# A one-core decoder layer: a four-slot ring for turned probabilities, context rows in a free buffer, value scaling in four parts, and idle accumulator banks for the first batch

## The chip, the core and the metric

The kernel runs on one core of a Trainium2 chip. The metric is the time of one execution on the device in microseconds (us). TensorE (PE) multiplies matrices into eight PSUM banks, VectorE (DVE) and ScalarE (ACT) empty the banks and do the element work, GpSimd (POOL) does part of the element work, and SyncE (SP) issues the DMAs, all on one queue. The engines meet only through semaphores.

## The reference, cut to what matters

`x` is 4 batches x 512 rows x 512 columns in float32. The layer adds three blocks to it, each behind a layer norm:

```python
q = (x @ Wq + bq).reshape(B, S, 16, 128)      # 16 heads
k = x @ Wk + bk ; v = x @ Wv + bv             # one key and one value head for all
attn = softmax(q k^T / sqrt(128)) ; out = (attn v) @ Wo + bo
...
attention = softmax((ctx Wq'^T + bq') (ctx Wk'^T + bk')^T)   # ctx: 4 x 512 x 256
x = x + einsum('bln,bmn->blm', layernorm(x), attention)
...
x = x + FFN(layernorm(x))     # 4-bit weights with scales, gate and up 512 -> 4096, tanh gelu, down
```

## The kernel before

Every product is done with operands that are split in a high and a low half (`mm3`, lines 199 to 201: high x high, low x high, high x low), so one 128x512 product over 128 rows is three matmuls.

The program has two stages. The first is the attention stage: `batches` runs over the batches, each in 17 **slots** `s` = 0 to 16 of four **steps** `j` = 0 to 3 (the last batch has three more slots). A slot is a pipeline over heads: in slot `s` PE computes the queries of head `s` (steps 2 and 3), the scores of head `s-1` (one 128-row tile in each step), the product of probabilities and values of head `s-3` (steps 0 and 1, `attend`), and the output projection of head `s-4` (`project`, one tile in each step). Head 16 stands for the scores of the cross attention. The slots of one batch run on into the next, so the first slots of a batch hold the last heads of the batch before. Each engine has its own `slot` function with the same steps; the order within an engine is the order in which these functions write the instructions out. The middle batches are one loop, with its seam at slot 14. The second stage is the feed-forward stage (`substeps`), which the change doesn't touch.

The life of one score tile: PE writes it to bank 4 or 5 (`scores`); DVE takes the maximum (`minus_max`, L1131); ACT takes the exponential into `prob`, which has two slots (`exponentials`, L966); DVE inverts the sum (L1118, L1120); ACT writes the high 16-bit half to `prob16` (`split_hi`, L976) and DVE the low one (`split_lo`, L1125); SP turns both by a transposing DMA into `turned16` (`turn_probabilities`, L595); PE uses them in `attend`. The buffer `prob16` has two slots, so `split_hi` of tile `j` waits until the DMA of the tile two steps earlier has landed:

```python
if j > 1:
    act.wait_ge(p_turned[j - 2], turn_count(b, h))
elif h or not (isinstance(b, int) and b == 0):
    act.wait_ge(p_turned[j + 2], turn_count(b, h - 1))
```

PE's `scores` of a tile waits until the exponential two tiles earlier has read the bank, and ACT and DVE work through their steps in order, so a wait on ACT delays all that stands behind it there: exponentials, `q_hi`, `at_hi`, weight copies.

Once per batch there are **items** (`item`, `item_hi_part`, `item_lo_part`; `ITEM_AT` and `EVICT_AT` say in which slot and step): four transposes of the normed rows (`LN1`, in slot 16 of the batch before), the keys (`KEY`) and the values (`VALT`), two transposes of the context (`CTX`, `CTX+1`) and the two cross-attention projections (`XQ`, `XK`). An item is written by PE into a bank of `ITEM_BANK` and emptied by ACT (high half) and DVE (low half, counted in `item_lo`). Before the change LN1, KEY and VALT use bank 7, which the queries use too, and CTX to XK use bank 6, which `attend` uses too; so the next item in the same bank waits for `item_lo` of the one before (for CTX+1 it is L781, for LN1 L762). The values are scaled and split on DVE in step 2 and 3 of slot 1 (`values_scale`, `values_split`) and turned by a DMA into `v16` (L633) in step 0 of slot 2; `attend` of head 0 in slot 3 needs them. The context rows have a buffer of their own, `ctx_sb`, loaded during the batch before. In the first batch the scales of the feed-forward weights are prepared in between (`prepare_rows` on DVE after slot 0, `prepare_scales` on POOL in slot 1, transposes on PE after slot 2, copies on ACT in slot 3), in banks 0 to 2, which `project` uses from slot 4 on.

In the last batch the slots 8 to 14 also unpack the first feed-forward weights: SP then issues a load of scale columns and one more transposing DMA in step 1 of each slot, ahead of the probabilities' (`load_columns`, `turn_codes`).

## Time and profile before

| | us |
|---|---|
| median of 3 runs | 1926.47 |
| the three runs | 1924.2, 1926.47, 1931.36 |
| the profiled execution's own time | 1929.77 |
| its span, first to last instruction | 1928.0 |
| mean granted TensorE clock | 0.996 of full |
| PE busy | 1854.2 (96%) |
| DVE busy | 1227.6 (64%) |
| ACT busy | 792.7 (41%) |
| POOL busy | 329.3 (17%) |

The profile's chain of work that ended last lies on PE's matmuls in the feed-forward stage. The busy share of an engine is a mean over both stages; the questions of this change lie in the attention stage, the first 890 us or so, and there in the waits of PE and in what the engine waited for.

### The profile page before, as it was taken

What the parts mean: (1) busy time and instruction counts of PE and PEld (TensorE: products, weight loads), DVE (VectorE), ACT (ScalarE), POOL (GpSimd) and SP (SyncE); (2) the same over time, 40 slices, a digit from 0 to 9 for tenths busy, and PEclk for the clock granted to TensorE, in tenths of its full rate; (3) what the DMA queues carried; (4) which work ended last, traced back from release to release, by engine and by line L of the source; (5) the groups of instructions that cost most, each with busy time, mean ns of one, the idle gap of its engine ahead of it and who ended that gap; (6) DMA issues with size and microseconds to landing.
All of it is one profiled execution on the core that took longest, in us unless ns stands there. A gap on an engine that the chain in (4) does not pass through costs nothing.

```text
span 1928.0 us, 25931 instructions
## 1 busy us (share of the span) xinstructions
PE 1854.2 (96%) x8256; PEld 1152.3 (60%) x8256; DVE 1227.6 (64%) x2510; ACT 792.7 (41%) x1499; POOL 329.3 (17%) x310
## 2 busy tenths in 40 slices
PE   5999989999999999988999999999999999999999
PEld 4766666666666666564655555555555555555555
DVE  6767887687867788776755555555555555555543
ACT  4766666565756667563322222222222222222221
POOL 2322122121322123221111111111111111111100
PEclk8999999999999999999999999999999999999999
DMA  6887678565866568872111121112111211121102
GB/s 130 162 151 143 121 144 169 131 128 110 174 133 127 119 137 158 128 127 63 55 42 52 50 62 36 49 49 65 33 51 49 63 37 50 50 59 41 49 19 87
DMA packets 449157, 173.66 MB, mean 90 GB/s; under 512 B 370985, under 2 KB 423977, under 8 KB 449065
## 3 DMA queue, kind: packets, MB, share of 16 engines
q1 hardware_dynamic: 449064, 172.57, 41.6%
q8 instruction: 42, 0.69, 0.1%
q14 instruction: 51, 0.41, 0.1%
HBM read 79.44 MB, written 4.98 MB: 44 GB/s over the span
## 4 chain that ended last, share of the span: by engine, by line
PE 53%; DVE 0%; issue 0%; ACT 0%
PE bank L199 18%; PE bank L201 17%; PE bank L200 17%; PE bank L400 0%; DVE x L1513 0%; DVE act_buf L1498 0%; DVE inter_lo L1506 0%; ACT inter_hi L1451 0%
## 5 line engine op out<-in xcount | busy, mean ns | idle before, releaser
L1441 ACT ACTIVATE act_buf<-bank,row_now 128x512 f32<-128x512 f32 x128 | 87.9, 687 | 477.0 <-PE bank L201 477.0
L1125 DVE SCALAR_TENSOR_TENSOR prob<-prob,rinv 128x512 f16<-128x512 f32 x272 | 224.5, 825 | 75.7 <-ACT prob L976 74.8
L976 ACT ACTIVATE prob<-prob,rinv 128x512 f16<-128x512 f32 x272 | 196.0, 720 | 133.3 <-DMA turned<-prob 82.7
L372 POOL TENSOR_TENSOR dq_w<-dq_turned,scale_cols 128x512 f32<-128x512 f16 x90 | 105.9, 1176 | 827.8 <-DMA dq_turned<-dq_codes 786.5
L966 ACT ACTIVATE prob<-bank,neg_max 128x512 f32<-128x512 f32 x272 | 185.9, 684 | 107.2 <-DVE neg_max L1131 102.3
L199 PE MATMUL bank<-wd_hi,inter_hi 128*128 128x512 f32 x512 | 224.6, 439 | 0.8 <-DVE x L1513 0.8
L1498 DVE SCALAR_TENSOR_TENSOR act_buf<-bank,row_now,act_buf 128x512 f32<-128x512 f32 x128 | 95.9, 750 | 189.7 <-PE bank L201 189.7
L1451 ACT ACTIVATE inter_hi<-act_buf 128x512 fp32r<-128x512 f32 x128 | 80.9, 632 | 303.6 <-DVE act_buf L1498 303.6
L1131 DVE TENSOR_REDUCE neg_max<-bank 128x1 f32<-128x512 f32 x272 | 186.1, 684 | 24.2 <-PE bank L201 22.8
L201 PE MATMUL bank<-wd_hi,inter_lo 128*128 128x512 f32 x512 | 200.3, 391 | 0.0
L200 PE MATMUL bank<-wd_lo,inter_hi 128*128 128x512 f32 x512 | 199.0, 389 | 0.0
L1513 DVE TENSOR_TENSOR x<-bank,x 128x512 f32<-128x512 f32 x256 | 170.1, 686 | 8.3 <-PE bank L201 8.3
L1506 DVE TENSOR_TENSOR inter_lo<-act_buf,inter_hi 128x512 fp32r<-128x512 f32 x128 | 89.3, 698 | 94.4 <-ACT inter_hi L1451 94.4
L199 PE MATMUL bank<-h3T_hi,wg_hi 128*128 128x512 f16 x384 | 146.5, 382 | 0.0
L200 PE MATMUL bank<-h3T_lo,wg_hi 128*128 128x512 f16 x384 | 145.5, 379 | 0.0
L201 PE MATMUL bank<-h3T_hi,wg_lo 128*128 128x512 f16 x384 | 145.5, 379 | 0.0
L199 PE MATMUL bank<-h3T_hi,wu_hi 128*128 128x512 f16 x384 | 145.5, 379 | 0.0
L200 PE MATMUL bank<-h3T_lo,wu_hi 128*128 128x512 f16 x384 | 145.5, 379 | 0.0
L201 PE MATMUL bank<-h3T_hi,wu_lo 128*128 128x512 f16 x384 | 145.5, 379 | 0.0
L199 PE MATMUL bank<-kT_hi,q_hi 128*128 128x512 f32 x256 | 125.2, 489 | 19.9 <-DVE q_lo L1136 11.3
L700 POOL TENSOR_TENSOR wq_lo<-wq_st,wq_hi 128x512 fp32r<-128x512 f32 x64 | 81.8, 1279 | 324.7 <-ACT wq_hi L986 324.7
L723 POOL TENSOR_TENSOR wo_lo<-wo_st,wo_hi 128x512 fp32r<-128x512 f32 x64 | 82.4, 1287 | 315.5 <-ACT wo_hi L1035 315.5
(178 smaller groups left out, 3688.2 us busy)
## 6 DMA issues: line engine op xcount, KB each, us to landing
scale_cols<-scales_T SPq DMA_DIRECT2D x96, 256.0 KB
wq_st<-in_L_attn_Wq_dram SPq DMA_DIRECT2D x64, 256.0 KB, 3.2
wo_st<-in_L_attn_Wo_dram SPq DMA_DIRECT2D x64, 256.0 KB, 3.0
turned<-prob SPq DMA_TRANSPOSE x260, 3.1
x<-in_x_dram SPq DMA_DIRECT2D x16, 256.0 KB, 3.3
packed<-L_ffn_gate_W_packed_dram SPq DMA_DIRECT2D x16, 256.0 KB, 2.9
packed<-n_L_ffn_up_W_packed_dram SPq DMA_DIRECT2D x16, 256.0 KB, 3.0
packed<-L_ffn_down_W_packed_dram SPq DMA_DIRECT2D x16, 256.0 KB, 4.0
```

The source lines that it names most:

```text
L199: pe.matmul(bank, w[0], m[0], start=start, stop=False, skip_group_check=True)
L200: pe.matmul(bank, w[0], m[1], start=False, stop=False, skip_group_check=True)
L201: return pe.matmul(bank, w[1], m[0], start=False, stop=stop, skip_group_check=True)
L372: ins = pool.tensor_tensor(dq[2][n % 2], dq[1][n % 2], scale_cols[:, n % 3, :], ALU.mult)
L966: act.activation(prob[:, j % 2, :], ps_s[j % 2][:], ACT.Exp, bias=neg_max[:, p, j:j + 1], accum_out=rsum[:, p, j:j + 1]).then_inc(exp_made, 1)
L976: act.activation(prob16[:, j % 2, 0, :], prob[:, j % 2, :], ACT.Copy, scale=rinv14[:, h % 2, j:j + 1]).then_inc(p_hi16_made, 1)
L1125: dve.scalar_tensor_tensor(out=prob16[:, j % 2, 1, :], in0=prob[:, j % 2, :], scalar=rinv14[:, h % 2, j:j + 1], in1=prob16[:, j % 2, 0, :] ...
L1131: dve.tensor_reduce(neg_max[:, h % 2, j:j + 1], ps_s[j % 2][:], AX.X, ALU.max, negate=True)\
L1441: act.activation(act_buf[n][:], product_banks(g, b, n)[0][:], ACT.Gelu_apprx_tanh, scale=row_now[:, gp, n, 0:1]).then_inc(gelu_made, 1)
L1498: dve.scalar_tensor_tensor(out=act_buf[n][:], in0=product_banks(g, b, n)[1][:], scalar=row_now[:, gp, n, 1:2], in1=act_buf[n][:], op0=ALU. ...
L1506: dve.tensor_tensor(i[1][:, n, :], act_buf[n][:], f32(i[0][:, n, :]), ALU.subtract)\
L1513: dve.tensor_tensor(xt, bank_d[t % 2][:], xt, ALU.add).then_inc(down_added, 1)
```

## The change

It does six things.

- `prob16` gets four slots, one for each step; `split_hi` of tile `j` waits for the DMA of the tile four steps earlier.
- To make room, `v_rows` becomes a part of `l2_rows`, and the context rows are loaded into `hn[:, 2:4]`. The load of the context moves from slot 4 of the batch before to slot 0, step 1, of its own batch.
- The value scaling is written in four parts, in steps 1, 2 and 3 of slot 1 and step 0 of slot 2; its DMA moves from slot 2, step 0, to step 1, behind one tile's turn and one `wo` load.
- CTX, CTX+1, XQ and XK and their evictions come one step earlier.
- LN1 of tile 2 uses bank 6; so tile 2 waits for the `attend` eviction, tile 3 for tile 1, and the next `attend` (head 14) for tile 2.
- In the first batch the items KEY to XK use banks 0 to 3; the queries don't wait for the key and value evictions, VALT comes in slot 0, step 3, and the scale preparation comes one slot later on each engine.

```diff
+    VALUES_AT = {(1, 1): 0, (1, 2): 1, (1, 3): 2, (2, 0): 3}
...
-            v_rows = sb("v_rows", [P, 2, S], F16)
+            l2_rows = sb("l2_rows", [P, 2, 2, S], F16)
+            v_rows = l2_rows[:, 0]
...
-            ctx_sb = sb("ctx_sb", [P, NT, C])
+            ctx_sb = hn[:, 2:4, :].rearrange("p a n -> p (a n)").rearrange("p (t c) -> p t c", t=NT)
...
-            prob16 = sb("prob16", [P, 2, 2, S], F16)
+            prob16 = sb("prob16", [P, NT, 2, S], F16)
...
-            ITEM_AT = {(0, 0): KEY, (1, 0): VALT, (1, 3): CTX, (2, 0): CTX + 1, (2, 1): XQ, (2, 2): XK}
-            EVICT_AT = {(0, 1): KEY, (0, 2): KEY_SPLIT, (1, 1): VALT, (2, 0): CTX, (2, 1): CTX + 1, (2, 2): XQ, (2, 3): XK}
-            ITEM_BANK = [ps_q] * 6 + [ps_pv] * 4 + [ps_q]
+            ITEM_AT = {(0, 0): KEY, (1, 0): VALT, (1, 2): CTX, (1, 3): CTX + 1, (2, 0): XQ, (2, 1): XK}
+            EVICT_AT = {(0, 1): KEY, (0, 2): KEY_SPLIT, (1, 1): VALT, (1, 3): CTX, (2, 0): CTX + 1, (2, 1): XQ, (2, 2): XK}
+            ITEM_BANK = [ps_q, ps_q, ps_pv, ps_q, ps_q, ps_q] + [ps_pv] * 4 + [ps_q]
+
+            def item_bank(n, first):
+                return (acc[0], acc[1], acc[2], acc[3], acc[0], acc[1])[n - KEY] if first and KEY <= n <= XK \
+                    else ITEM_BANK[n]
...
-                        if j == 0 and s == 2:
+                        if j == 1 and s == 2:
                             sp.wait_ge(v_split, b + 1)
                             sp.wait_ge(pv_mm, START + b * H)
...
-                        if j == 2 and s == 4 and not last:
-                            sp.wait_ge(item_mm, START + b * ITEMS + CTX + 2)
-                            sp.dma_start(ctx_sb[:], ctx_dram[b + 1]).then_inc(ctx_loaded, 16)
+                        if j == 1 and s == 0:
+                            sp.wait_ge(item_mm, START + b * ITEMS + LN1 + NT)
+                            sp.dma_start(ctx_sb, ctx_dram[b]).then_inc(ctx_loaded, 16)
...
-                        if h < 2:
+                        if h < 2 and not first:
                             pe.wait_ge(item_pre, START + b * 2 + h + 1)
...
+                        if h == H - 2 and not last:
+                            pe.wait_ge(item_lo, split_count(b + 1, 2))
...
-                            elif n < KEY:
-                                pe.wait_ge(item_lo, split_count(b + 1, n - 1))
-                            item(*item_at(b, s, j, last), ITEM_BANK[n])
+                            elif n == 1:
+                                pe.wait_ge(item_lo, split_count(b + 1, 0))
+                            elif n == 2:
+                                pe.wait_ge(at_lo_made, START + b * H + H - 2)
+                            elif n == 3:
+                                pe.wait_ge(item_lo, split_count(b + 1, 1))
+                            item(*item_at(b, s, j, first, last), item_bank(n, first), first)
...
-                    if j > 1:
-                        act.wait_ge(p_turned[j - 2], turn_count(b, h))
-                    elif h or not (isinstance(b, int) and b == 0):
-                        act.wait_ge(p_turned[j + 2], turn_count(b, h - 1))
-                    act.activation(prob16[:, j % 2, 0, :], prob[:, j % 2, :], ACT.Copy,
+                    if h or not (isinstance(b, int) and b == 0):
+                        act.wait_ge(p_turned[j], turn_count(b, h - 1))
+                    act.activation(prob16[:, j, 0, :], prob[:, j % 2, :], ACT.Copy,
...
                     elif n == VALT:
-                        pe.wait_ge(q_lo_made, START + b * H + 1)
+                        if not first:
+                            pe.wait_ge(q_lo_made, START + b * H + 1)
...
-                        if j == 3 and s == 1 and first:
+                        if j == 3 and s == 2 and first:
                             prepare_scales()
...
+                        if s == 3 and j == 1 and first:
+                            turn_scales()
...
+                def values_part(b, part):
...
+                    if part == 0:
+                        dve.wait_ge(item_pre, START + b * 2 + 2)
+                        dve.tensor_reduce(v_max[:], vf, AX.X, ALU.max).then_inc(v_reduced, 1)
+                    elif part == 1:
+                        dve.tensor_reduce(v_min[:], vf, AX.X, ALU.min, negate=True).then_inc(v_prepared, 1)
...
+                    elif part == 2:
...
+                        dve.tensor_scalar(v_rows[:, 0, :], vf, v_factor[:], None, ALU.mult).then_inc(v_hi16_made, 1)
+                    else:
+                        dve.wait_ge(v_hi16_made, b + 1)
+                        dve.scalar_tensor_tensor(out=v_rows[:, 1, :], in0=vf, scalar=v_factor[:], in1=v_rows[:, 0, :],
+                                                 op0=ALU.mult, op1=ALU.subtract).then_inc(v_split, 1)
...
-                        if s == 1 and j == 2:
-                            values_scale(b)
-                        if s == 1 and j == 3:
-                            values_split(b)
+                        if (s, j) in VALUES_AT:
+                            values_part(b, VALUES_AT[s, j])
...
-                    if s == 0 and first:
-                        prepare_rows()
+                        if s == 2 and j < 2 and first:
+                            rows_of(j)
+                        if s == 2 and j == 2 and first:
+                            prepare_rows()
```

Three places show what stands in a row now. The first is DVE in the loop, slot 1 from the maximum of step 2 to the query split of step 3, before (`v_max`, `v_min`, `v_factor` and `v_back` are the value scaling, `rinv` the inverse sums, `q1_lo` the low half of head 1's queries):

```order
L1131 TENSOR_REDUCE neg_max<-bank4 128x1 [waits s_mm]
L1125 SCALAR_TENSOR_TENSOR prob16<-prob,rinv14,prob16 128x512 [waits p_hi16_made]
L1091 ISA
L1092 TENSOR_REDUCE v_max<-hn 128x1 [waits item_pre]
L1093 TENSOR_REDUCE v_min<-hn 128x1
L1095 TENSOR_SCALAR v_max<-v_max,v_min 128x1 [waits v_prepared]
L1097 TENSOR_SCALAR v_max<-v_max 128x1 [waits v_prepared]
L1100 TENSOR_SCALAR v_factor<-v_max 128x1 [waits v_prepared]
L1102 TENSOR_SCALAR v_back<-v_max 128x1
L1118 RECIPROCAL rinv<-rsum 128x1 [waits exp_made]
L1120 TENSOR_SCALAR rinv14<-rinv 128x1 [waits rsum_inv]
L1135 REGISTER_ALU
L1136 SCALAR_TENSOR_TENSOR q1_lo<-bank7,bq,q1_hi 128x512 [waits q_hi_made]
```

and of the change, from the same maximum (`wd0_lo` is the low half of the turned context, the eviction of CTX):

```order
L1152 TENSOR_REDUCE neg_max<-bank4 128x1 [waits s_mm]
L1146 SCALAR_TENSOR_TENSOR prob16<-prob,rinv14,prob16 128x512 [waits p_hi16_made]
L1113 TENSOR_REDUCE v_min<-hn 128x1
L1114 REGISTER_ALU
L1116 TENSOR_SCALAR v_max<-v_max,v_min 128x1 [waits v_prepared,v_reduced]
L1119 TENSOR_SCALAR v_max<-v_max 128x1 [waits v_prepared]
L1122 TENSOR_SCALAR v_factor<-v_max 128x1 [waits v_prepared]
L1124 TENSOR_SCALAR v_back<-v_max 128x1
L1139 RECIPROCAL rinv<-rsum 128x1 [waits exp_made]
L1141 TENSOR_SCALAR rinv14<-rinv 128x1 [waits rsum_inv]
L1086 REGISTER_ALU
L1096 TENSOR_TENSOR wd0_lo<-bank6,wd0_hi 128x2x128 [waits item_hi]
L1096 TENSOR_TENSOR wd0_lo<-bank6,wd0_hi 128x2x128
```

One reduction has left this step for the step before, and the eviction of CTX now stands ahead of the query split.

The second place is SP's queue at slots 1 and 2 of the loop, before (`v16` is the turned values):

```order
L595 DMA_TRANSPOSE turned16<-prob16 128x8x128 [waits pv_mm,p_split] x4
L579 DMA wq_st<-in_L0_attn_Wq_dram 128x4x128 [waits wq_lo_made]
L633 DMA_TRANSPOSE v16<-v_rows 128x8x128 [waits pv_mm,v_split]
L595 DMA_TRANSPOSE turned16<-prob16 128x8x128 [waits pv_mm,p_split]
L583 DMA wo_st<-in_L0_attn_Wo_dram 128x512 [waits wo_lo_made]
L595 DMA_TRANSPOSE turned16<-prob16 128x8x128 [waits pv_mm,p_split] x3
```

and of the change:

```order
L604 DMA_TRANSPOSE turned16<-prob16 128x8x128 [waits pv_mm,p_split] x4
L588 DMA wq_st<-in_L0_attn_Wq_dram 128x4x128 [waits wq_lo_made]
L604 DMA_TRANSPOSE turned16<-prob16 128x8x128 [waits pv_mm,p_split]
L592 DMA wo_st<-in_L0_attn_Wo_dram 128x512 [waits wo_lo_made]
L642 DMA_TRANSPOSE v16<-l2_rows 128x8x128 [waits pv_mm,v_split]
L604 DMA_TRANSPOSE turned16<-prob16 128x8x128 [waits pv_mm,p_split] x3
```

The turn of the values moved behind one tile's turn and one load.

The third is PE in slot 16, tiles 2 and 3 of LN1 (`ident,hn`) with a score tile and a projection between them, before:

```order
L762 MATMUL bank7<-ident,hn 128x128 [waits h_ready,item_lo]
L762 MATMUL bank7<-ident,hn 128x128 x3
L199 MATMUL bank5<-kT_hi,q1_hi 128x512 [waits exp_made]
L200 MATMUL bank5<-kT_lo,q1_hi 128x512
L201 MATMUL bank5<-kT_hi,q1_lo 128x512
L199 MATMUL bank3<-wo0_hi,at0_hi 128x512
L200 MATMUL bank3<-wo0_lo,at0_hi 128x512
L201 MATMUL bank3<-wo0_hi,at0_lo 128x512
L762 MATMUL bank7<-ident,hn 128x128 [waits h_ready,item_lo]
```

and of the change:

```order
L770 MATMUL bank6<-ident,hn 128x128 [waits h_ready,at_lo_made]
L770 MATMUL bank6<-ident,hn 128x128 x3
L202 MATMUL bank5<-kT_hi,q1_hi 128x512 [waits exp_made]
L203 MATMUL bank5<-kT_lo,q1_hi 128x512
L204 MATMUL bank5<-kT_hi,q1_lo 128x512
L202 MATMUL bank3<-wo0_hi,at0_hi 128x512
L203 MATMUL bank3<-wo0_lo,at0_hi 128x512
L204 MATMUL bank3<-wo0_hi,at0_lo 128x512
L770 MATMUL bank7<-ident,hn 128x128 [waits h_ready,item_lo]
```

Nothing moved in the row; tile 2 has another bank and another wait.

## Rows read from the trace of the kernel before

**Rows 1.** The page's head and its busy times, span shares and instructions per engine.

```profile
span 1928.0 us, 25931 instructions
PE 1854.2 (96%) x8256; PEld 1152.3 (60%) x8256; DVE 1227.6 (64%) x2510; ACT 792.7 (41%) x1499; POOL 329.3 (17%) x310
```

**Rows 2.** Busy us per engine (instructions), granted clock, DMA share, GB/s, by stretch.

```profile
700.00:850.00 150.00, 140.63 (x593) 92.94 (x594) 115.00 (x264) 95.94 (x194) 44.86 (x39) 0.99 0.83 140
809.00:824.00 15.00, 12.92 (x53) 8.34 (x54) 11.31 (x31) 9.10 (x19) 4.16 (x5) 1.00 0.77 131
838.00:843.00 5.00, 4.68 (x14) 3.68 (x15) 3.71 (x10) 4.20 (x10) 1.28 (x1) 0.66 0.63 93
960.00:1928.00 968.00, 963.97 (x4369) 550.80 (x4367) 501.20 (x910) 204.27 (x328) 104.08 (x113) 1.00 0.17 50
```

**Rows 3.** PE's waits, whole span: us in total, times, longest.

```profile
PE bank L199 <- DVE q_lo L1136: 11.3, 14, 1.7
PE bank L781 <- DVE wd_lo L1078: 9.7, 4, 2.6
PE bank L199 <- ACT prob L966: 8.9, 9, 2.1
PE bank L762 <- DVE hT_lo L1071: 5.3, 6, 1.2
```

**Rows 4.** ACT's waits, whole span.

```profile
ACT prob L976 <- DMA turned<-prob: 82.7, 74, 3.9
```

**Rows 5.** Waits in 60:200 (first row) and 700:850 us.

```profile
PE bank L199 <- DVE q_lo L1136: 2.2, 2, 1.2
...
PE bank L199 <- ACT prob L966: 6.0, 6, 2.1
PE bank L199 <- DVE at_lo L1204: 2.2, 4, 0.8
...
ACT prob L976 <- DMA turned<-prob: 25.2, 16, 3.9
```

**Rows 6.** Timeline near 837 us: start, us, work [idle before, releaser].

```profile
836.88 0.72 ACT L976 ACTIVATE prob<-prob,rinv 128x512 f16<-128x512 f32 x1 [3.90 <-DMA turned<-prob]
...
838.32 0.50 PE L199 MATMUL bank<-kT_hi,q_hi 128*128 128x512 f32 x1 [2.15 <-ACT prob L966]
```

**Rows 7.** Timeline, second batch, slots 1 to 3: ACT, PE, SP, PE.

```profile
239.39 0.72 ACT L976 ACTIVATE prob<-prob,rinv 128x512 f16<-128x512 f32 x1 [1.82 <-DMA turned<-prob]
...
243.10 0.66 PE L781 MATMUL bank<-ident,ctx_sb 128*128 128x128 f32 x4 [2.56 <-DVE wd_lo L1078]
...
246.28 1.25 SPq L633 DMA_TRANSPOSE v<-v_rows  x1
...
254.28 0.39 PE L199 MATMUL bank<-turned,v 128*128 128x512 f16 x1
```

**Rows 8.** Timeline, slot 16 of the first batch: DVE, then PE.

```profile
209.10 0.69 DVE L1071 TENSOR_TENSOR hT_lo<-bank,hT_hi 128x512 fp32r<-128x512 f32 x1
209.70 0.68 DVE L1131 TENSOR_REDUCE neg_max<-bank 128x1 f32<-128x512 f32 x1
...
207.29 0.65 PE L762 MATMUL bank<-ident,hn 128*128 128x128 f32 x4 [1.20 <-DVE hT_lo L1071]
```

**Rows 9.** PE's waits in the first 60 us.

```profile
PE bank L199 <- DVE q_lo L1136: 3.4, 2, 1.7
PE bank L781 <- DVE wd_lo L1078: 2.4, 1, 2.4
PE bank L199 <- issue: 1.2, 1, 1.2
```

**Rows 10.** DMA issues with us to landing; L1125's ns min/median/max.

```profile
turned<-prob SPq DMA_TRANSPOSE x260, 3.1
v<-v_rows SPq DMA_TRANSPOSE x4, 3.7
...
L1125 DVE SCALAR_TENSOR_TENSOR prob<-prob,rinv x272: 739/744/1449, 32.0 to 881.1; 128x512 f16<-128x512 f32 x136
```

More of the change, by code:

```diff
@@ L210, in decoder_layer @@
                        w_lo_made, v_made, in_lo_made, h_ready)
-        pool_started = (wq_lo_made, wo_lo_made, dq_weight, *p_turned)
+        pool_started = (wq_lo_made, wo_lo_made, dq_weight, *p_turned, *l2_turned)
         def start(engine, sems):
@@ L755, in turn_cross_weights, with item @@
                     mm.then_inc(once_mm, 1)
-                def item(b, n, bank):
+                def item(b, n, bank, first):
                     if n < KEY:
@@ L775, in item @@
                             pe.wait_ge(at_lo_made, START + b * H)
-                        else:
+                        elif not first:
                             pe.wait_ge(item_lo, split_count(b, n - 1))
@@ L836, in project, with attend @@
                         mm.then_inc(wo_mm, 1)
-                def attend(b, h, half):
+                def attend(b, h, half, last):
                     if half == 0:
@@ L865, in scores, with turn_scales @@
                         (kk[0][:], kk[1][:]), True, True).then_inc(s_mm, 1)
+                def turn_scales():
+                    for n in range(3):
+                        pe.wait_ge(scales_scaled, n + 1)
+                        for c in range(4):
+                            mm = pe.transpose(acc[n][:, c * P:(c + 1) * P], scale_cols[:, n, c * P:(c + 1) * P],
+                                              ident[:])
+                        mm.then_inc(scales_mm, 1)
                 def slot(b, s, first, last):
@@ L874, in slot @@
                                 pe.wait_ge(xm_added, START + (b - 1) * NT + s - CROSS_AT)
-                            attend(*pv_head, j)
+                            attend(*pv_head, j, last and pv_head[0] == b)
                         if j >= 2 and s < H:
-                            queries(b, s, HALVES[j - 2])
+                            queries(b, s, HALVES[j - 2], first)
                         if last and s >= H and l3_at(s, j) is not None:
@@ L898, in slot @@
                             cross_product(b - 1, s - CROSS_AT, ps_pv, False)
-                    if s == 2 and first:
-                        for n in range(3):
-                            pe.wait_ge(scales_scaled, n + 1)
-                            for c in range(4):
-                                mm = pe.transpose(acc[n][:, c * P:(c + 1) * P], scale_cols[:, n, c * P:(c + 1) * P],
-                                                  ident[:])
-                            mm.then_inc(scales_mm, 1)
+                        if s == 3 and j == 1 and first:
+                            turn_scales()
                 for n in range(NT):
-                    item(0, n, acc[n])
+                    item(0, n, acc[n], True)
                 turn_cross_weights()
@@ L1005, in slot @@
                     pv_head = owner(b, s, 3, H, first)
-                    if s == 3 and first:
-                        for n in range(3):
-                            act.wait_ge(scales_mm, n + 1)
-                            act.activation(scale_cols[:, n, :], acc[n][:], ACT.Copy).then_inc(scales_out, 1)
                     for j in range(NT):
+                        if s == 3 and j == 3 and first:
+                            for n in range(3):
+                                act.wait_ge(scales_mm, n + 1)
+                                act.activation(scale_cols[:, n, :], acc[n][:], ACT.Copy).then_inc(scales_out, 1)
                         if j == 2 and last and 0 <= s - 1 - UNIT0 < UNITS:
@@ L1019, in slot @@
                             ib, n = evict_at(b, s, j, first, last)
-                            item_hi_part(ib, n, ITEM_BANK[n])
+                            item_hi_part(ib, n, item_bank(n, first and ib == b))
                         if j == 1 and pv_head:
@@ L1199, in slot @@
                             ib, n = evict_at(b, s, j, first, last)
-                            item_lo_part(ib, n, ITEM_BANK[n])
+                            item_lo_part(ib, n, item_bank(n, first and ib == b))
                         if j == 1 and pv_head:
```

87 lines of the change are left out of this document (42 added, 45 removed).

## The prediction

> **What bounds the kernel now.** I read the page's busy times first: PE works for 1854.2 of 1928.0 us, so at most about 74 us can be won without less work on PE, and the change takes no matmul away [rows 1]. The busy times by stretch come next. The feed-forward stage has PE busy for 963.97 of 968 us; the change doesn't touch it [rows 2]. What can be won lies in the attention stage: from 700 to 850 us PE has 140.63 busy of 150, which leaves 9.4 us idle, while DVE has 115.00 and ACT 95.94 [rows 2]. Then I read PE's waits by what ended them, for those that the change aims at: the split of the queries 11.3 us, the split of the context 9.7, the exponentials 8.9, the split of the normed rows 5.3 [rows 3]. These sum to 35.2 us, the ceiling for the change but for the clock. Last come ACT's waits for the turn of a tile: 82.7 us in 74 waits [rows 4]. ACT doesn't bound the kernel, so these cost only where they end in a wait of PE. The timeline shows one such chain: ACT stands 3.90 us for the landing of a turn, starts the split at 836.88, comes late to the exponential behind it, and PE's scores start 2.15 us late at 838.32 [rows 6].
>
> The profiled execution takes 1929.77 us, 3.3 us over the median of 1926.47. I work out savings from its trace and take them from the median.
>
> **Part 1: four slots in `prob16`.** A turn lands 3.1 us after its issue (median of 260) [rows 10]. With two slots a split of step `j` waits for the turn of two steps earlier; with four it has two further steps. From 700 to 850 us 593 matmuls take 140.63 us, 0.237 each [rows 2]; a step has 12 of them, 2.8 us, so two steps are some 5.7 us and even the longest of ACT's waits, 3.90 us, should fall to nothing. No instruction is added. What PE gets of it: in the last batch, where slots 8 to 14 put code turns ahead of these on SP, PE's waits on exponentials are 6.0 us and those on `at_lo` 2.2, while ACT waits 25.2 us for turns in the same stretch [rows 5]. In the first batch from 60 to 200 us the waits on the query split are 2.2 us [rows 5]. Of the query split's 11.3 us in all, 3.4 lie in the first 60 us (part 4) and 2.2 are counted just now; 5.7 remain [rows 3, 5, 9], of which I take a third, 2 us, since the loop seam and the layer norms delay DVE there as well. At 838 to 843 us, right behind the chain above, the granted clock is 0.66, between the two levels of 1.2 and 2.4 GHz; if PE doesn't stand, (1 - 0.66) x 5 = 1.7 us come back [rows 2]. Sum: 6.0 + 2.2 + 2.2 + 2 + 1.7 = 14.1, so **14 us**.
>
> What is late next? In the busy 15 us at 809 to 824 PE has 12.92 and DVE 11.31 [rows 2], so DVE leaves room for PE to win its 2.08 us there and little more. The lower bound: if DVE or the landing takes over most of it, 5 us stay (the two longest kinds by half, (6.0 + 2.2) / 2, and 1). The upper bound is all waits on exponentials and the 5.7 + 2.2 on the query split, with the clock and `at_lo`: 8.9 + 7.9 + 1.7 + 2.2 = 20.7, taken as 20.
>
> **Part 2: LN1 of tile 2 in another bank.** PE waits there for `hT_lo` 5.3 us in six waits, two at each of three batch ends [rows 3]; one of them is 1.20 us at 207.29 [rows 8]. With tile 2 in bank 6 it can be written at once. But DVE is back to back at that place, `hT_lo` at 209.10 and the next maximum at 209.70, neither with idle time before it [rows 8]: the split isn't made earlier by PE's being earlier, and KEY still needs tile 3, and `attend` of head 14 now needs tile 2. So I take 0.65 us a batch, x 3, **2 us**; bounds 0 (DVE keeps its pace) and 6 (the whole 5.3 and a little behind it).
>
> **Part 3: CTX to XK a step earlier, the value scaling in four parts, the turn later.** Before, CTX+1 waits for the split of CTX, 2.56 us at 243.10, and 9.7 us in four [rows 3, 7]. Now the split stands one step later than the item instead of in a row behind a query split and the whole value scaling, so by the order of DVE I count 0.6 us of wait on CTX+1. But XQ and XK stand closer to the splits that they need: XQ in (2, 0) needs the split of CTX+1 in the same step, behind a maximum and a probability split (0.68 and 0.74 us rows, the second in [rows 10], the first in [rows 8]), which I count at about 0.8, not 0, and XK at 0.4. Together 1.8 take the place of 2.4 or so, and ACT's wait of 1.82 us at 239.39 goes into part 1 [rows 7]: a gain of 0.6, and with DVE's step 2 of slot 1 shorter by one 0.68 us reduction, 1 us, per batch. Against it stands the turn of the values. It is issued at 246.28 and lands 3.7 us later, at 249.98; `attend` of head 0 starts its first use at 254.28 [rows 7, 10], 4.3 us of margin. Behind one turn and a `wo` load I count it 3.3 us later: one step of 2.8 us, and 0.5 for the queue, an estimate. A margin of 1.0 us stays; I charge 0.3 us per batch for the cases where it doesn't. First batch's gain is in part 4, so 0.7 x 3 = **2 us**. Bounds: 8 (the 7.3 us of the three later batches' CTX+1 waits, 9.7 - 2.4, all gone, and DVE's step) and -4 (values 1.3 us late in three batches). The context load moves to slot 0, a slot before its use, and is hidden by that slot's 4 x 2.8 = 11 us; if it weren't, PE would wait at CTX, a case like rival (c).
>
> **Part 4: the start of the first batch.** PE waits there 3.4 us on the query split, 2.4 on the context split and 1.2 on its own queue [rows 9]. The other banks lift the first two waits from PE. But from the first score on, DVE sets the pace of these slots: its order holds the maxima, the splits and the items' evictions back to back, and the 3.2 us of scale rows, formerly between slots 0 and 1, now stand in slot 2, where they meet the evictions of XQ and XK. PE's earlier items find the same DVE. I take **0.5 us**; bounds 6 (the two first waits whole) and -3 (the moved 3.2 us in a place without cover).
>
> On GpSimd the scale preparation moves to slot 2 as well, beside `split_lo`. Rows: `split_lo` (L1125) takes 744 ns at the median and 1449 at most, so something holds it back at times by 0.705 us [rows 10]. The Trainium skill, in "SBUF — State Buffer", section "SBUF: two separate sides", says why that may be: a GpSimd operation and a VectorE operation with two SBUF inputs claim one shared pair of ports, and the loser is blocked for the whole instruction; `split_lo` has two. By that rule the preparation's three operations could block it three times, 2.1 us by the row, and the sum would be 1910.1 in place of 1908.0. The trace shows no row of `split_lo` held by this preparation, so by the row the price is nothing.
>
> **Sum.** 14 + 2 + 2 + 0.5 = 18.5 us; 1926.47 - 18.5 = 1908.0.
>
> **The rivals.**
>
> (a) *All of it comes back.* If DVE has slack wherever ACT was late, the ceiling of 35.2 us goes nearly whole, with the clock: about 33 us, 1893 (1885 to 1898). For it: DVE is at 77% in 700 to 850 (115.00 of 150) [rows 2]. Against it: the waits at `hT_lo` and the first slots stand on DVE's own chain, where it has no gap [rows 8].
>
> (b) *The wait moves, and the ring doesn't do what it says.* ACT was late because turns land late; `attend` needs the same turns, and SP's one queue isn't faster. If the landing or DVE's splits are next by a hair, PE's wait changes its name from the exponential to `p_turned` or `at_lo`. Then the ring gives 5 or less and the other parts nothing: 1917 to 1931, say 1922. For it: DMA engines are busy for 0.83 of 700 to 850 [rows 2]; a ring doesn't lessen this. Against it: `attend` comes in the slot after next, 10 us behind the turns, and PE's waits name the exponentials, not the turns [rows 5].
>
> (c) *Slower: the values come too late.* `v16` is now issued behind a turn that waits for a probability split and a load, and behind `values_split`, whose last part is one step later. It decides if the turn lands more than 4.3 us later than before [rows 7, 10], i.e. with 1 us more than I count; past 2 us more it eats all of part 3. At 5 us late PE stands 5 us at each of four batch starts, and each stand costs the clock of a place like 838 (1.7 us) [rows 2]: 4 x 6.7 = 27, less some 5 won elsewhere, 1948.
>
> **How the numbers follow.** Forecast 0.59; (a) 0.12; (b) 0.24; (c) 0.05. All terms low at once would be 5 + 0 - 4 - 3 = -2, which I leave to the rivals; the ring at its low 5 us with the other parts at 0.5 in all gives 5.5, 1921. The ring, LN1 and part 3 all high give 20 + 5.3 + 8 = 33.3, 1893. The range 1893 to 1921 holds the forecast, half of (a) and over half of (b): 0.59 + 0.06 + 0.14 = 0.79. A measurement of this kernel tells 0.5%, 9.6 us, from no change: 1916.8 to 1936.1 counts as same. Faster: the forecast's 0.59 and (a)'s 0.12, 0.71; same: (b), 0.24; slower: (c), 0.05.
>
> **What would show it.** Part 1 is right if ACT's waits on turns fall from 82.7 us to under 15 and PE's waits on exponentials from 700 to 850 us from 6.0 to under 1.5, with the clock near 838 at full; it is wrong if PE instead waits for turns or `at_lo` by as much. Part 2: waits on `hT_lo` under 3 us, with at most 0.5 of new wait in `attend` of head 14. Part 3: no wait of PE on the turn of the values over 1 us; waits on `wd_lo` under 4 us, with new ones on `xq`'s inputs no larger than 2 per batch. Part 4: the first `attend` of the first batch starts within 3 us of where it does now. The whole is wrong if the feed-forward stage changes its length, or if DVE's busy share in 700 to 850 goes over 0.9.

## The result, and the profile after

The changed kernel takes 1899.78 us (median of 4 runs, 1898.54 to 1900.02), the kernel before 1926.66 (4 runs, 1924.2 to 1931.36): a ratio of 0.9856, interval 0.9837 to 0.9876. That is 26.9 us less; 18.5 were forecast, with a range that reaches 33 us down.

The head of the profile after, and its busy times (to be held against [rows 1]):

```profile
span 1896.7 us, 25934 instructions
PE 1846.5 (97%) x8256; PEld 1152.0 (61%) x8256; DVE 1242.3 (65%) x2510; ACT 792.4 (42%) x1499; POOL 332.8 (18%) x310
```

The spans differ by 31.3 us, more than the medians, since the profiled run of before lay 3.1 us over its median and this one 1.2 under its own. PE does the same 8256 matmuls in 7.7 us less: some of the gain is clock. The busy times by stretch (us in the stretch; busy us of PE, PEld, DVE, ACT, POOL with instructions; granted clock, DMA share, GB/s), first the last batch and the place at 838, then the first batch's items of the kernel after:

```profile
700.00:850.00 150.00, 146.84 (x645) 98.24 (x644) 131.46 (x279) 103.57 (x210) 44.42 (x37) 1.00 0.87 148
836.00:844.00 8.00, 7.71 (x37) 4.87 (x36) 7.04 (x19) 6.24 (x14) 0.00 (x0) 1.00 0.88 125
36.00:44.00 8.00, 6.12 (x16) 4.00 (x15) 7.91 (x17) 5.36 (x11) 1.27 (x1) 0.57 0.50 109
```

and like stretches of the kernel before, the items of whose first batch come some 4 us later:

```profile
836.00:844.00 8.00, 5.85 (x19) 4.50 (x19) 5.08 (x11) 6.32 (x13) 2.44 (x2) 0.79 0.65 115
40.00:48.00 8.00, 6.20 (x18) 4.64 (x19) 5.43 (x16) 4.76 (x10) 1.27 (x1) 0.57 0.69 149
```

In the last batch PE is idle for 3.2 of 150 us, where it was 9.4 [rows 2], and the drop of the clock at 836 isn't in this trace. The first batch's items still run at 0.57.

PE's waits of the kernel after (us in total, times, longest):

```profile
PE bank L202 <- DVE q_lo L1157: 5.9, 4, 3.4
PE bank L202 <- DVE wd_lo L1096: 5.5, 4, 1.6
PE bank L202 <- DVE hT_lo L1089: 3.9, 7, 1.0
...
PE bank L202 <- ACT prob L984: 1.5, 3, 0.9
...
PE bank L790 <- DVE wd_lo L1096: 1.1, 3, 0.4
...
PE bank L202 <- DMA v<-l_rows: 0.8, 1, 0.8
```

Against [rows 3]: the query split fell from 11.3 to 5.9, the exponentials from 8.9 to 1.5, the normed rows from 5.3 to 2.9 (now at `attend` and KEY, no more at the transposes; the row's 3.9 also hold 1.0 at the first key product of the first batch, which took 1.7 before and isn't among the 5.3), the second context item (L790, before L781) from 9.7 to 1.1. In its place XQ (L202) waits for the same split, 5.5 us, which is new in this size. Of the 35.2 us in these four kinds, 5.9 + 1.1 + 5.5 + 1.5 + 2.9 = 16.9 are left. ACT's waits for turns, 82.7 us in [rows 4], have left its list.

### The profile page after: what moved, and what is told of

It reads as the page before. It is cut to its first block, busy times and chain, and to the rows that moved or that the text cites. A ratio compares the mean times of both kernels' runs of the same rounds, so it can differ in the third digit from the quotient of the medians.

```text
span 1896.7 us, 25934 instructions
## 1 busy us (share of the span) xinstructions
PE 1846.5 (97%) x8256; PEld 1152.0 (61%) x8256; DVE 1242.3 (65%) x2510; ACT 792.4 (42%) x1499; POOL 332.8 (18%) x310
## 4 chain that ended last, share of the span: by engine, by line
PE 53%; DVE 0%; issue 0%; ACT 0%
PE bank L202 18%; PE bank L204 18%; PE bank L203 18%; PE bank L403 0%; DVE x L1535 0%; DVE act_buf L1520 0%; DVE inter_lo L1528 0%; ACT inter_hi L1473 0%
## 5 line engine op out<-in xcount | busy, mean ns | idle before, releaser
L1146 DVE SCALAR_TENSOR_TENSOR prob<-prob,rinv 128x512 f16<-128x512 f32 x272 | 236.4, 869 | 12.0 <-ACT prob L992 11.2
L202 PE MATMUL bank<-wd_hi,inter_hi 128*128 128x512 f32 x512 | 224.6, 439 | 0.8 <-DVE x L1535 0.8
L202 PE MATMUL bank<-h3T_hi,wg_hi 128*128 128x512 f16 x384 | 146.6, 382 | 0.0
L202 PE MATMUL bank<-h3T_hi,wu_hi 128*128 128x512 f16 x384 | 145.5, 379 | 0.0
L708 POOL TENSOR_TENSOR wq_lo<-wq_st,wq_hi 128x512 fp32r<-128x512 f32 x64 | 81.8, 1278 | 305.6 <-ACT wq_hi L1002 305.6
L731 POOL TENSOR_TENSOR wo_lo<-wo_st,wo_hi 128x512 fp32r<-128x512 f32 x64 | 82.4, 1287 | 294.0 <-ACT wo_hi L1053 294.0
L202 PE MATMUL bank<-kT_hi,q_hi 128*128 128x512 f32 x256 | 124.5, 486 | 7.5 <-DVE q_lo L1157 5.9
```

Of the source, the lines that this page charges most:

```text
L202: pe.matmul(bank, w[0], m[0], start=start, stop=False, skip_group_check=True)
L1146: dve.scalar_tensor_tensor(out=prob16[:, j, 1, :], in0=prob[:, j % 2, :], scalar=rinv14[:, h % 2, j:j + 1], in1=prob16[:, j, 0, :], op0=AL ...
```

## The experiments

Twelve kernels were run: b_ring4 is the kernel before with one part of the change, the others are the changed kernel with a part undone or an edit more. Times are medians; what an undone part costs is its time less 1899.78.

| kernel | us | against the changed kernel |
|---|---|---|
| u_ring2: ring of two in effect | 1917.04 | +17.3 |
| u_ring3: ring of three in effect | 1899.43 | -0.4 |
| b_ring4: before, with the ring of four alone | 1908.74 | +9.0 |
| u_start: the first batch's start undone | 1899.82 | 0.0 |
| u_ln1: LN1 in one bank | 1899.85 | +0.1 |
| u_ctxval: items and value scaling undone | 1907.94 | +8.2 |
| u_ctx: the items alone undone | 1903.11 | +3.3 |
| u_val: the value scaling alone undone | 1904.07 | +4.3 |
| ctxval_fill: u_ctxval and idle work on PE | 1902.40 | +2.6 |
| xq_later: XQ and XK a step later | 1898.40 | -1.4 |
| v_early: that, and the value turn a step earlier | 1898.33 | -1.5 |
| best: that, and one wait less in the first batch | 1896.95 | -2.8 |

The runs of one kernel spread over 0.4 to 4.9 us, so a difference under 1 us between medians tells nothing here, and one of 1.4 little where the runs overlap. The twelve ran on two chips; u_start, u_ln1 and u_ring3, of which the first two ran on one and the third on the other, lie within 0.4 us of the changed kernel, so the chips add little to these differences. The parts undone one by one sum to 17.3 + 0.0 + 0.1 + 8.2 = 25.6 of 26.9 us, so by their times they hardly lean on each other.

### The ring

**u_ring2** puts the old wait back and keeps the buffer:

```diff
+                    if j >= 2:
+                        act.wait_ge(p_turned[j - 2], turn_count(b, h))
+                    elif h or not (isinstance(b, int) and b == 0):
+                        act.wait_ge(p_turned[j + 2], turn_count(b, h - 1))
                     act.activation(prob16[:, j, 0, :], prob[:, j % 2, :], ACT.Copy,
```

> The changed kernel with the wait of the two-slot ring put back: the high split of a tile also waits for the turn of the tile two steps earlier, the four slots stay. Theory (PE paid for ACT's waits on turns, and nothing else took them away): 1914 to 1921 us, that is 14 to 21 over the changed kernel's 1899.8, with ACT's waits on turns again at 70 to 90 us and PE's waits on exponentials over 6. Rival (the other parts of the change removed the same waits, so the ring is worth little beside them): under 1906 us.

It took 1917.04 us. ACT's wait on turns and PE's on exponentials and query splits came back (ACT, then PE, whole span):

```profile
ACT prob L996 <- DMA turned<-prob: 72.3, 68, 3.8
...
PE bank L202 <- DVE q_lo L1161: 10.7, 12, 3.4
...
PE bank L202 <- ACT prob L984: 7.7, 10, 1.5
...
PE bank L403 <- DVE h3T L414: 3.1, 2, 1.6
...
PE bank L202 <- DVE at_lo L1230: 2.1, 4, 0.8
```

**b_ring4** is the reverse: the kernel before, with `prob16` of four slots and the context rows in `hn[:, 2:4]`, loaded in slot 0, for room; nothing else of the change.

```diff
-            ctx_sb = sb("ctx_sb", [P, NT, C])
...
+            ctx_sb = hn[:, 2:4, :].rearrange("p a n -> p (a n)").rearrange("p (t c) -> p t c", t=NT)
...
-            prob16 = sb("prob16", [P, 2, 2, S], F16)
+            prob16 = sb("prob16", [P, NT, 2, S], F16)
...
-                    if j > 1:
-                        act.wait_ge(p_turned[j - 2], turn_count(b, h))
...
+                        act.wait_ge(p_turned[j], turn_count(b, h - 1))
```

> The kernel before with the four-slot ring alone, and the context rows in the free buffer, which makes the room; items, values, banks and the first batch are those of before. Theory (the ring is worth the 17.2 us of its undoing, whatever the other parts do): 1908 to 1912 us. Rival (ring and other parts need each other, DVE being next): over 1916 us.

It took 1908.74, with the kernel before at 1926.35 on the same chip: 17.6 us, about what undoing gives. The ring stands by itself and makes two thirds of the result. PE's waits with it alone:

```profile
PE bank L780 <- DVE wd_lo L1075: 9.5, 4, 2.4
PE bank L199 <- DVE q_lo L1133: 6.5, 7, 1.7
PE bank L761 <- DVE hT_lo L1068: 5.2, 6, 1.2
...
PE bank L199 <- ACT prob L965: 2.2, 3, 0.9
```

The exponentials lose 6.7 us and the query split 4.8 against [rows 3], and the waits of the other parts (9.7 and 5.3 there) stay about as they were.

**u_ring3** asks how many slots it takes: the split also waits for the turn of three tiles earlier.

```diff
+                    if j >= 3:
+                        act.wait_ge(p_turned[j - 3], turn_count(b, h))
+                    elif h or not (isinstance(b, int) and b == 0):
+                        act.wait_ge(p_turned[j + 1], turn_count(b, h - 1))
```

> The changed kernel where the high split of a tile also waits for the turn of the tile three steps earlier, as a ring of three slots would. Theory (the longest waits of the two-slot ring were 3.8 to 3.9 us, a step is 2.8 us, so one further step covers nearly all but the chains of the last batch): 1901 to 1904 us. Rival (the gain grows evenly with the slots): 1907 to 1910 us, half of the 17.2.

1899.43 us: the third slot gives everything, the fourth nothing that can be measured. What is left of ACT's wait on turns:

```profile
ACT prob L996 <- DMA turned<-prob: 1.8, 2, 1.1
```

Even the theory had left 1 to 4 us for the fourth slot. A step is 2.8 us; one more step takes the longest wait of 3.8 to 1.1.

### The first batch and the normed rows

**u_start** puts the items of the first batch back into the banks, steps and waits of the later batches, and the scale rows between slots 0 and 1:

```diff
-                return (acc[0], acc[1], acc[2], acc[3], acc[0], acc[1])[n - KEY] if first and KEY <= n <= XK \
-                    else ITEM_BANK[n]
+                return ITEM_BANK[n]
...
-                        if s == 2 and j < 2 and first:
-                            rows_of(j)
-                        if s == 2 and j == 2 and first:
-                            prepare_rows()
+                    if s == 0 and first:
+                        rows_of(0)
+                        rows_of(1)
+                        prepare_rows()
```

> The changed kernel with the first batch's start put back: items of the first batch in the banks and steps of the later batches, with their waits, and the scale rows on DVE between slots 0 and 1 and on GpSimd in slot 1. Theory (the start is worth the 4.6 us by which the second batch-0 slots moved against the first key product): 1903 to 1906 us. Rival (the prediction's term: DVE sets the pace there, 0.5 us): 1899 to 1901 us.

1899.82 us, no difference. The theory fell, and the rival held. It had been read from the two traces: counted from the first key product, the first `attend` came 5.7 us earlier in the kernel after. With the start undone it comes 2.5 us later, and the end of the attention stage 1.5 us; of that the medians show nothing. PE's waits in the first 60 us, of the kernel after and then of u_start:

```profile
PE bank L202 <- DVE q_lo L1157: 3.4, 1, 3.4
PE bank L202 <- DVE wd_lo L1096: 1.6, 1, 1.6
```

```profile
PE bank L202 <- DVE wd_lo L1092: 1.7, 1, 1.7
PE bank L202 <- DVE q_lo L1153: 1.7, 1, 1.7
PE bank L786 <- DVE wd_lo L1092: 1.2, 1, 1.2
PE bank L202 <- issue: 1.2, 1, 1.2
```

Much the same few us under other names: with the kinds left out here, and without the wait for the first rows, 7.1 against 8.5 us. PE comes earlier and waits for the same DVE; of the 1.4 us between them the medians show nothing. The rest of the 5.7 us belongs to the items and the value scaling (u_ctxval: 3.0 us at that place).

**u_ln1** puts tile 2 of LN1 back into bank 7, with the waits of before:

```diff
-            ITEM_BANK = [ps_q, ps_q, ps_pv, ps_q, ps_q, ps_q] + [ps_pv] * 4 + [ps_q]
+            ITEM_BANK = [ps_q] * 6 + [ps_pv] * 4 + [ps_q]
...
-                        if h == H - 2 and not last:
-                            pe.wait_ge(item_lo, split_count(b + 1, 2))
...
```

> The changed kernel with all four transposes of the normed rows in one bank again, and without the new wait of the product of head 14. Theory (slot 15 to slot 16 lost 1.3, 1.6 and 1.1 us in the traces): 1903 to 1905 us, 4 over the changed kernel. Rival (the prediction's 2 us, DVE keeps its pace): 1901 to 1902.5 us.

1899.85 us. Its trace has PE's waits on `hT_lo` at 5.2 us in six and 1.3 in one, where the kernel after has 3.9 in all: 2.6 us of wait less with the change, of which the medians show 0.1. Theory and rival both fell, since both expected more.

### The items and the value scaling

**u_ctxval** takes back both edits of part 3:

```diff
-            ITEM_AT = {(0, 0): KEY, (1, 0): VALT, (1, 2): CTX, (1, 3): CTX + 1, (2, 0): XQ, (2, 1): XK}
-            EVICT_AT = {(0, 1): KEY, (0, 2): KEY_SPLIT, (1, 1): VALT, (1, 3): CTX, (2, 0): CTX + 1, (2, 1): XQ, (2, 2): XK}
+            ITEM_AT = {(0, 0): KEY, (1, 0): VALT, (1, 3): CTX, (2, 0): CTX + 1, (2, 1): XQ, (2, 2): XK}
+            EVICT_AT = {(0, 1): KEY, (0, 2): KEY_SPLIT, (1, 1): VALT, (2, 0): CTX, (2, 1): CTX + 1, (2, 2): XQ, (2, 3): XK}
...
-    VALUES_AT = {(1, 1): 0, (1, 2): 1, (1, 3): 2, (2, 0): 3}
+    VALUES_AT = {(1, 2): (0, 1), (1, 3): (2, 3)}
...
-                        if j == 1 and s == 2:
+                        if j == 0 and s == 2:
                             sp.wait_ge(v_split, b + 1)
```

> The changed kernel with the context and cross projection items in the steps of before, the value scaling in two parts and its turn in step 0 of slot 2. Theory (0.6 to 0.9 us in each later batch, as in the traces): 1901 to 1903 us. Rival (the new wait of 1.3 us of the cross query product on the context split eats the gain, the old steps are as good): 1898 to 1900 us.

1907.94 us: 8.2, where the theory gave 3.2 at most and the rival nothing. PE's timeline at the second context item of the second batch (start, us, work):

```profile
235.00 0.40 PE L204 MATMUL bank<-kT_hi,q_lo 128*128 128x512 f32 x1
237.76 0.69 PE L790 MATMUL bank<-ident,hn 128*128 128x128 f32 x4 [2.37 <-DVE wd_lo L1096]
238.18 0.71 PE L202 MATMUL bank<-kT_hi,q_hi 128*128 128x512 f32 x1
238.69 0.63 PE L203 MATMUL bank<-kT_lo,q_hi 128*128 128x512 f32 x1
239.11 0.63 PE L204 MATMUL bank<-kT_hi,q_lo 128*128 128x512 f32 x1
...
241.67 0.40 PE L204 MATMUL bank<-wd_hi,xwT_lo 128*128 128x512 f32 x1
241.91 0.39 PE L202 MATMUL bank<-wd_hi,xwT_hi 128*128 128x512 f32 x1
```

After a stand of 2.37 us the matmuls start 0.43 us apart instead of 0.23, for about 3.5 us: the lower of the two levels of the clock. The granted clock by stretch shows it in all three later batches:

```profile
234.00:242.00 8.00, 5.25 (x18) 3.86 (x18) 7.39 (x18) 5.64 (x12) 1.27 (x1) 0.79 0.37 74
450.00:458.00 8.00, 5.25 (x19) 4.06 (x19) 7.37 (x18) 5.62 (x12) 1.27 (x1) 0.79 0.40 74
666.00:674.00 8.00, 6.86 (x25) 5.07 (x26) 5.59 (x16) 4.74 (x10) 1.27 (x1) 0.79 0.77 162
```

That is (1 - 0.79) x 8 = 1.7 us at each place, 5 us in all, beside the waits. **ctxval_fill** puts it to the test: the same kernel, with nine matmuls that nothing reads, into the idle query bank, ahead of the second context item in the later batches. It takes no work away, and the item itself comes no earlier.

```diff
+                        if n == CTX + 1 and not first:
+                            pe.wait_ge(q_lo_made, START + b * H + 2)
+                            for c in range(3):
+                                mm3(pe, ps_q[:], (wkv_p[0][:, 0, c, :], wkv_p[1][:, 0, c, :]),
+                                    (hT[0][:, c, :], hT[1][:, c, :]), c == 0, c == 2)
```

> The kernel of u_ctxval (items and value scaling as before the change, 1907.9 us) with nine matmuls into the idle query bank that nothing reads, issued ahead of the second context item in the three later batches, where PE otherwise stands 2.4 us; they add work and take none away. Theory (more than half of the 8.1 us was the clock that fell behind these stands, 5.2 us in the profiled run at the three places): 1902 to 1905 us, with the granted clock at full behind the items. Rival (the time is the waits themselves, the clock follows from elsewhere): 1907 to 1909 us.

1902.40 us: more work, and 5.5 us less. The context item starts 2.75 us behind the score product ahead of it, where it was 2.76, so the fill made that item no earlier:

```profile
233.36 0.39 PE L204 MATMUL bank<-kT_hi,q_lo 128*128 128x512 f32 x1
...
236.11 0.66 PE L795 MATMUL bank<-ident,hn 128*128 128x128 f32 x4 [0.28 <-DVE wd_lo L1101]
```

The clock at the three places:

```profile
234.00:242.00 8.00, 7.09 (x32) 5.20 (x32) 6.64 (x17) 5.86 (x12) 1.28 (x1) 1.00 0.63 129
450.00:458.00 8.00, 7.37 (x33) 5.64 (x32) 5.65 (x14) 4.85 (x11) 0.00 (x0) 1.00 0.78 165
666.00:674.00 8.00, 8.00 (x37) 5.87 (x36) 5.18 (x9) 4.35 (x9) 0.00 (x0) 1.00 0.91 138
```

So about two thirds of what undoing part 3 costs, 5.5 of 8.2, go with the clock. The rest wasn't split further; PE's waits on `wd_lo` are 10.8 us in u_ctxval and 6.6 in the kernel after. **u_ctx** and **u_val** undo its two halves (the first piece of the diff above, and the other two).

> The changed kernel with the context and cross projection items in the steps of before; the value scaling stays in four parts with its later turn. Theory (the items' place is what the 8.1 us of undoing both are worth: the second context item waits for its split behind DVE's values, and the wait drops the clock): 1903 to 1907 us, with PE's wait at the second context item of 1.5 us or more in each batch. Rival (the value scaling in one piece is what makes DVE late): 1899 to 1901 us.

> The changed kernel with the value scaling in two parts and its turn in step 0 of slot 2, as before; the items stay a step earlier. Theory (the items' place is what counts): 1900 to 1902 us. Rival (DVE's row in step 3 of slot 1 is what makes the splits late): 1904 to 1908 us, with PE's waits on the context split over 2 us in each batch and the clock below full behind them.

1903.11 and 1904.07 us: 3.3 and 4.3, and 8.2 together. u_ctx lies at the lower edge of its theory's range and u_val at that of its rival's, but neither half carries the 8.2 alone: each half takes work out of the same row of DVE. u_val's trace has waits of 2.0 us at XQ, but the clock fell behind them only in one of the later batches, so there the rival was right in the time, and in part in the reason. In u_ctx the waits at CTX+1 are 1.6 us, and the clock stays at full at the items of the later batches, so the theory's reason fell there. Its trace has a drop from 864 to 872 us (0.79, 1.7 us), far from the items; how much of the 3.3 us that is, no run shows.

### What is next

**xq_later** moves only XQ and XK back a step:

```diff
-            ITEM_AT = {(0, 0): KEY, (1, 0): VALT, (1, 2): CTX, (1, 3): CTX + 1, (2, 0): XQ, (2, 1): XK}
+            ITEM_AT = {(0, 0): KEY, (1, 0): VALT, (1, 2): CTX, (1, 3): CTX + 1, (2, 1): XQ, (2, 2): XK}
```

> The changed kernel with only the cross projections XQ and XK back in steps 1 and 2 of slot 2, CTX and CTX+1 staying early. Theory (XQ's wait of 1.3 us in three batches and 1.6 in the first, with the clock of 0.5 behind the latter, goes, since the split it needs has a step more): 1893 to 1896 us. Rival (DVE sets the pace of the slot and the wait turns up at the next scores): 1899 to 1901 us.

1898.40 us, 1.4 less where 4 to 7 were expected, and its runs (1898.2 to 1898.89) overlap those of the kernel after. XQ's wait is gone, and XK has one in its place, for XQ's split in the same bank; and at 244.83 PE is held for 0.15 us at the first product with the values:

```profile
240.21 0.50 PE L202 MATMUL bank<-wd_hi,xwT_hi 128*128 128x512 f32 x1 [0.86 <-DVE xq_lo L1102]
244.83 0.39 PE L202 MATMUL bank<-turned,v 128*128 128x512 f16 x1 [0.15 <-issue]
```

**v_early** adds the turn of the values in step 0 of slot 2 (in the value turn's branch of SP, `j == 0` in place of `j == 1`). **best** also lets XK of the first batch, which has its own bank, go without the wait for XQ's eviction:

```diff
-                        pe.wait_ge(item_lo, split_count(b, n - 1))
+                        if n == XQ or not first:
+                            pe.wait_ge(item_lo, split_count(b, n - 1))
```

> The changed kernel with the cross projections a step later, as in xq_later (1898.4 us), and the turn of the values back in step 0 of slot 2, the scaling still in four parts. Theory (in xq_later PE reached the first product with the values when their turn had just landed, 3.7 to 3.9 us after its issue, and this gave the gain of the cross projections back): 1895 to 1897.5 us. Rival (DVE's next maximum or the projection's wait for xq takes it all the same): 1898 to 1899 us.

> As v_early, and in the first batch the second cross projection doesn't wait for the eviction of the first one, which lies in another bank there (2.57 us of wait in xq_later). Theory: 1893 to 1896 us, 1.5 to 2.5 less than v_early. Rival (DVE sets the pace of the first slots, as the undoing of the first batch's part showed with 0.0 us): the same as v_early within 0.5 us.

1898.33 and 1896.95 us. The turn of the values gave nothing that can be told (-0.1), so it wasn't what kept xq_later's gain small. XK's wait on the bank is the likelier reason: 0.86 us in a later batch where XQ had waited 1.3, and 2.57 in the first where XQ had waited 1.6. `best` lies between its theory and its rival. `best` beats both kernels: 0.9839 of before, interval 0.9824 to 0.9854, its slowest run (1897.57) under the changed kernel's fastest (1898.54), though the two weren't timed beside each other. In its first batch the wait at XK (2.57 us in xq_later) becomes one of 2.3 us at `attend`:

```profile
PE bank L202 <- DVE xk_lo L1103: 2.3, 1, 2.3
```

so what its last edit of 1.4 us gives is close to what the runs can tell.

## Why the prediction was right, and where its terms were off

The measured 1899.78 lies in the range, but 8.2 us under the forecast and only 6.8 over the 1893 of rival (a). By the parts the sum missed 3.3 us in the ring and 6.2 in part 3, and had 1.9 too much in part 2 and 0.5 in part 4; 1.3 us of the 26.9 belong to no part. Rival (a) still isn't what happened: 16.9 of its 35.2 us of wait are left.

**What bounds the kernel** held: the feed-forward stage has 960.75 busy of 964.7 us after, it lasts as long as before (from the end of the transposes ahead of it to the end of the span 986.3 us before and 986.2 after), and no new engine took over. DVE's share from 700 to 850 us is 131.46 of 150, 0.88, just under the 0.9 that the prediction named as its bound.

**Part 1, the ring, 14 us: measured 17.3 and 17.6.** The mechanism was right: ACT's wait on turns went to nothing and PE's waits on exponentials from 700 to 850 us from 6.0 to 0.9. The sign at 838, the clock at full, came as well, but it doesn't tell: in u_ring2, with the ring of two in effect, the clock is at full there too, as it is over all of 832 to 848,

```profile
838.00:843.00 5.00, 5.00 (x24) 4.00 (x23) 4.23 (x10) 4.19 (x11) 1.29 (x1) 1.00 0.46 88
```

so the term of 1.7 us isn't shown to be the ring's. The waits were worth more than counted. From u_ring2 to the kernel after the exponentials lose 7.7 - 1.5 = 6.2 us (counted 6.0), the query split 10.7 - 5.9 = 4.8 (counted 2.2 + 2), `at_lo` its 2.1 (counted 2.2), and the transposes behind the last batch, whose wait on `h3T` falls from 3.1 to 1.2, another 1.9, which wasn't in the sum. These are 15.0 of the 17.3 us, against 12.4 of wait in the forecast; the other 2.3 weren't followed to a line. That the sum of 14 came so close is in part luck, the clock's term standing in for waits that were missing. Rival (b), that turns or DVE would take the wait over, didn't come: the third slot already leaves 1.8 us of wait.

**Part 2, LN1, 2 us: measured 0.1,** under what can be told. Its signs came: at the batch ends the waits on `hT_lo` fell from 5.3 us to 2.9, 0.5 or 0.6 of it at each `attend` of head 14, and the time still didn't move. So the step from less wait to less time failed here; where the 2.4 us went wasn't followed. The prediction's lower bound, that DVE keeps its pace, is what came.

**Part 3, 2 us: measured 8.2. This is the term that was sized wrong.** The waits were about as counted, 1.9 us in a later batch for the 2.4 of u_ctxval: 0.4 at CTX+1, 0.2 at XK and XQ's new 1.3,

```profile
234.67 0.50 PE L202 MATMUL bank<-wd_hi,xwT_hi 128*128 128x512 f32 x1 [1.30 <-DVE wd_lo L1096]
```

What was missing is the clock. The prediction priced it at one place, 838 us, where the trace of before showed a drop in the last batch, and took the stands of CTX+1 by their length. In the trace of before that is all that they cost in the later batches: behind the stand of 2.56 us at 243.10 [rows 7] the granted clock is 1.00 in the stretch

```profile
236.00:248.00 12.00, 8.52 (x40) 6.08 (x39) 10.64 (x28) 7.29 (x16) 1.34 (x2) 1.00 0.55 93
```

But with the ring alone, a like stand of 2.4 us drops it in two of three batches (b_ring4):

```profile
448.00:460.00 12.00, 9.33 (x30) 7.11 (x30) 8.39 (x20) 7.03 (x14) 1.27 (x1) 0.72 0.65 140
664.00:672.00 8.00, 5.67 (x21) 4.69 (x22) 6.18 (x18) 5.53 (x13) 1.28 (x1) 0.79 0.57 122
```

It doesn't follow that part 3 is worth more behind the ring: no run has part 3 without it, and by the times all the edits beside the ring are worth 9.0 us with it (1908.74 to 1899.78) and 9.6 without (1926.66 to 1917.04). The trace of before is also one execution of a kernel whose executions have mean granted clocks of 0.994 to 0.996, and it has 0.996; others may hold such drops. A hint did stand in the trace of before: the first batch's like stand of 2.4 us [rows 9] lies where the clock is 0.57 from 40 to 48 us. Why a stand of about 2.4 us drops the clock at one place and not at another wasn't settled.

**The turn of the values** was taken to have 1.0 us of margin. It has less: issued at 241.12, first used at 245.04, 3.92 us later, where the landing takes 3.7 us in [rows 10] and 3.5 at the median after:

```profile
241.12 1.24 SPq L642 DMA_TRANSPOSE v<-l_rows  x1
...
245.04 0.39 PE L202 MATMUL bank<-turned,v 128*128 128x512 f16 x1
```

It cost 0.8 us once, in the first batch, which keeps the sign of at most 1 us; in u_ring3, whose time is the same, that wait is 1.67 us, so the sign held by little. v_early shows that the place of the turn is worth nothing that can be told. Rival (c) was close: its point of decision was a turn 4.3 us nearer to its use than the 8.0 of before, and it came 4.1 nearer.

**Part 4, 0.5 us: measured 0.0.** The reason given, that DVE sets the pace and PE's earlier items find the same DVE, agrees with u_start's waits. The sign named for it (first `attend` within 3 us of before) failed all the same, since part 3 acts there too.

**The blocking on GpSimd.** The Trainium skill, in "SBUF — State Buffer", section "SBUF: two separate sides", lets a GpSimd operation that reads SBUF block a VectorE operation with two SBUF inputs. Here the trace agrees in part. One `split_lo` (L1146) began at 50.05 while the scale preparation (L718) ran and took 0.78 us, near its usual 0.74; beside the weight split L708 behind it, one took 1.13:

```profile
48.77 3.47 POOL L718 TENSOR_TENSOR scale_cols<-packed,row_factor 128x512 f32<-128x512 f32 x2 [9.62 <-DVE row_back L1204]
...
54.35 1.27 POOL L708 TENSOR_TENSOR wq_lo<-wq_st,wq_hi 128x512 fp32r<-128x512 f32 x1
...
50.05 0.78 DVE L1146 SCALAR_TENSOR_TENSOR prob<-prob,rinv 128x512 f16<-128x512 f32 x1
...
55.05 1.13 DVE L1146 SCALAR_TENSOR_TENSOR prob<-prob,rinv 128x512 f16<-128x512 f32 x1
```

All 67 of the 272 that took over 0.95 us overlap a weight split on GpSimd (L708 or L731), but so do 51 shorter ones; no run tests what holds them. The 2.1 us that the rule would have cost by the preparation didn't come.

## What to carry to other kernels

In a ring between an engine and a DMA one further slot, a step of 2.8 us, was enough for waits of up to 3.8 us. What it is worth is read not from the waits of the engine at the ring but from those of the bounding engine right behind them; count these over the whole span, not in the stretch where they are plainest. A stand of the bounding engine costs its length and, where TensorE's clock falls behind it, more: here 1.7 us behind a stand of 2.4. Price such stands with the clock too, and fill them with idle matmuls to see which of the two it is. Waits that shrink are no gain yet either: 2.4 us less at the batch ends gave nothing. A landmark that comes earlier in a trace is no gain yet: here undoing the first batch's start put its first `attend` 2.5 us later, and the medians didn't move.

## What was not expected of the hardware

Idle matmuls made a kernel faster: nine in each of three places, 0.23 us apart, took 5.5 us off the whole, since the granted clock stayed at 1.00 where it had been 0.79 over 8 us. And stands of the same length (2.4 to 2.6 us, at the same instruction) left the clock at full in one kernel and halved it for some 3.5 us in another.
